# Graph-and-expert network on one core: lookup masks and one-hot matrices of the first edge layer kept in DRAM and loaded by the second

### Which function is being tuned?

```python
def reference(x, src, dst, edge_type_64, ...):
    edge_index = jnp.stack([src, dst])
    x = x + _L0_gnn_ref(_layernorm(x, axis=-1), edge_index, ...)
    x = x + _L0_ffn_ref(_layernorm(x, axis=-1)[None], ...)[0]
    x = x + _L1_gnn_ref(_layernorm(x, axis=-1), edge_index, edge_type_64, ...)
    x = x + _L1_ffn_ref(_layernorm(x, axis=-1)[None], ...)[0]
    return x

# first graph layer (8 heads of 32)
h_src = h[src]; h_dst = h[dst]
alpha = leaky_relu(einsum(h_src, a_src) + einsum(h_dst, a_dst))
alpha = segment_softmax(alpha, dst)
agg = segment_sum(h_src * alpha[:, :, None], dst)

# second graph layer (4 heads of 64)
mod_k = K[src] + 0.2 * rel_w[edge_relations][:, None, :]
scores = einsum('ehd,ehd->eh', Q[dst], mod_k) / D ** 0.5
w = segment_softmax(scores, dst)
agg = segment_sum(w[:, :, None] * V[src], dst)
```

### What does the change do?

The first edge layer stores each `to_dst` mask (512 KB a batch, bf16) and each group of four `of_dst` one-hots (256 KB, f32) to two new DRAM tensors, and makes a mask or a one-hot over an old one only after the old one's store has landed. The second layer loads `to_dst`, `of_dst` and the one-hot of a lot's first node from there; `to_typ` is still made by VectorE. The making of `of_dst` on VectorE and ScalarE, and of `to_dst` and `node0` on VectorE, is gone there. GpSimd adds 3 steps of 16 in place of 5, and VectorE the others. Two small fills move from GpSimd to VectorE.

```diff
+    k.step_to = dram("step_to", [P, STEPS * P], BF16)
+    k.step_of = dram("step_of", [P, STEPS, P], F32)
...
+    kept = [sem(f"one_hots_kept{j}") for j in two]
+    PER_BATCH = 16 * (1 + GROUPS)
...
+    def wait_kept(eng, m):
+
+        if m >= 0:
+            eng.wait_ge(kept[m % 2], PER_BATCH * (m // 2 + 1))
...
+        def keep_one_hots(m):
+            sp.wait_ge(masks_ready, m + 1)
+            sp.dma_start(k.step_to[:, m * BATCH * P:(m + 1) * BATCH * P], to_dst[m % R][:, :]).then_inc(kept[m % 2], 16)
+            for q in range(GROUPS):
+                sp.wait_ge(hot_ready, m * GROUPS + q + 1)
+                at = m * BATCH + q * GROUP
+                sp.dma_start(k.step_of[:, at:at + GROUP, :], of_dst[q][:, :, :]).then_inc(kept[m % 2], 16)
+
+        for m in ring:
             load_rel(m)
             load_cut(m)
-            if m == R:
-                sp.dma_start(bias[:, :], a["L0_gnn_bias"].partition_broadcast(P)).then_inc(bias_in, 16)
+        sp.dma_start(bias[:, :], a["L0_gnn_bias"].partition_broadcast(P)).then_inc(bias_in, 16)
+        for m in range(BATCHES):
+            if m + R < BATCHES:
+                sp.wait_ge(diff_ready, m + 1)
+                load_rel(m + R)
+                load_cut(m + R)
+            keep_one_hots(m)
+        for m in (BATCHES - 2, BATCHES - 1):
+            wait_kept(sp, m)
 
...
         def hot(m, q):
             at = m * BATCH + q * GROUP
             wait(v, summed, at - BATCH + GROUP)
+            wait_kept(v, m - 1)
...
         def masks(m):
             if m >= BATCHES:
                 return
-            act.wait_ge(rel_in[m % R], 16 * (m // R + 1))
+            act.wait_ge(steps_in[m % R], 32 * (m // R + 1))
+            wait_kept(act, m - R)
...
-    by_pool = [t for t in range(TAIL) if t % BATCH in (1, 3, 7, 9, 13)]
+    by_pool = [t for t in range(TAIL) if t % BATCH in (3, 7, 13)]
...
@@ -1198,33 +1215,56 @@
     def _(sp):
         def load_labels(h):
             b = h % 2
-            steps = slice(h * CHUNK, (h + 1) * CHUNK)
-            sp.dma_start(to_dst[b][:, :], k.step_rel[steps, :].rearrange("s e -> (s e)").partition_broadcast(P)
-                         ).then_inc(rel_in[b], 16)
+            sp.dma_start(to_dst[b][:, :], k.step_to[:, h * CHUNK * P:(h + 1) * CHUNK * P]).then_inc(labels_in[b], 16)
             if b:
                 return
             for half in two:
                 steps = slice((h + half) * CHUNK, (h + half + 1) * CHUNK)
                 sp.dma_start(to_typ[h // 2 % 2][half * F:(half + 1) * F, :],
                              k.step_typ[steps, :].rearrange("s e -> (s e)").partition_broadcast(F)
-                             ).then_inc(rel_in[b], 16)
+                             ).then_inc(labels_in[b], 16)
+            m = h * CHUNK // LONG
+            if h * CHUNK % LONG == 0:
+                wait(sp, summed, m * LONG - 2 * LONG)
+                sp.dma_start(node0[m % 2][:, :], k.step_of[0, m * LONG, :].partition_broadcast(H)
+                             ).then_inc(labels_in[b], 16)
+
+        def load_hots(g):
+            wait(sp, summed, (g - GROUPS + 1) * GROUP)
+            sp.dma_start(of_dst[g % GROUPS][:, :, :], k.step_of[:, g * GROUP:(g + 1) * GROUP, :]
+                         ).then_inc(hot_in[g % GROUPS], 16)
...
         for h in two:
             load_labels(h)
         for m in two:
             load_cut(m)
-        for h in range(2, CHUNKS):
-            sp.wait_ge(looked, (h - 1) * CHUNK_PAIRS)
-            load_labels(h)
-            m = h * CHUNK // LONG
-            if h * CHUNK % LONG == LONG // 2 and m >= 2:
-                sp.wait_ge(diff_ready, m - 1)
-                load_cut(m)
+        for g in range(GROUPS):
+            load_hots(g)
+
+        def slot_of_labels(h):
+            return (h - 1) * CHUNK_PAIRS - PAIRS2 - 2
+
+        def slot_of_hots(g):
+            return ((g - GROUPS + 1) * GROUP + FIRST_SUM - 2) // QP
+
+        h, g = 2, GROUPS
+        while h < CHUNKS or g < STEPS // GROUP:
+            if h < CHUNKS and (g == STEPS // GROUP or slot_of_labels(h) <= slot_of_hots(g)):
+                sp.wait_ge(looked, (h - 1) * CHUNK_PAIRS)
+                load_labels(h)
+                m = h * CHUNK // LONG
+                if h * CHUNK % LONG == LONG // 2 and m >= 2:
+                    sp.wait_ge(diff_ready, m - 1)
+                    load_cut(m)
+                h += 1
+            else:
+                load_hots(g)
+                g += 1
...
-        pool.memset(run[:, 0:1], NEG).then_inc(filled, 1)
-        pool.memset(back[:, :], NEG).then_inc(filled, 1)
...
-        def hot(m, q):
-            at = m * LONG + q * GROUP
-            wait(v, summed, at + GROUP - GROUPS * GROUP)
-            v.tensor_tensor(of_dst[q % GROUPS][:, :, :], k.iota_row[:, :].unsqueeze(1).to_broadcast([P, GROUP, P]),
-                            k.rel_col[:, at:at + GROUP].unsqueeze(2).to_broadcast([P, GROUP, P]), ALU.is_equal
-                            ).then_inc(hot_ready, 1)
-
         def masks(h):
-            b, m = h % 2, h * CHUNK // LONG
-            v.wait_ge(rel_in[b], (16 if b else 48) * (h // 2 + 1))
-            if h * CHUNK % LONG == 0:
-                c.inc(v.tensor_scalar(node0[m % 2][:, :], k.iota_row[0:H, :], to_dst[b][0:H, 0:1], None,
-                                      ALU.is_equal))
-            if b == 0:
-                typ = to_typ[h // 2 % 2]
-                c.inc(v.tensor_scalar(typ[:, :], typ[:, :], typ_no[:, 0:1], None, ALU.is_equal))
-                c.wait()
-            v.tensor_scalar(to_dst[b][:, :], to_dst[b][:, :], k.iota_col[:, 0:1], None, ALU.is_equal
-                            ).then_inc(masks_ready, 1)
+            v.wait_ge(*labels_of(h))
+            typ = to_typ[h // 2 % 2]
+            v.tensor_scalar(typ[:, :], typ[:, :], typ_no[:, 0:1], None, ALU.is_equal).then_inc(masks_ready, 1)
...
+        c.link(v.memset(run[:, 0:1], NEG))
+        c.link(v.memset(back[:, :], NEG))
...
-                    hot(m, 3)
-                elif q == 13 and more:
-                    hot(m, 5)
                 if q == 0:
                     score_reduce(m, PAIRS2 - 1)
                 elif more:
                     score_reduce(m + 1, q - 1)
-                if q == 0 and m:
-                    hot(m - 1, 7)
-                elif q == 1:
+                if q == 1:
                     ends_of_steps(m, made)
...
-                if q % 4 == 1 and (m + 1) * LONG // CHUNK + q // 4 + 1 < CHUNKS:
-                    masks((m + 1) * LONG // CHUNK + q // 4 + 1)
+                ahead = (m + 1) * LONG // CHUNK + q // 4 + 1
+                if q % 8 == 5 and ahead < CHUNKS:
+                    masks(ahead)
...
-        def hot(m, q):
-            at, made = m * LONG + q * GROUP, 5 * scalar_no(m, q)
-            wait(act, summed, at + GROUP - GROUPS * GROUP)
-            for j in range(GROUP):
-                act.activation(of_dst[q % GROUPS][:, j, :], k.iota_row[:, :], ACT.Abs, scale=-1.0,
-                               bias=k.rel_col[:, at + j:at + j + 1]).then_inc(scalar_hot, 1)
-            act.wait_ge(scalar_hot, made + GROUP)
-            act.activation(of_dst[q % GROUPS][:, :, :], of_dst[q % GROUPS][:, :, :], ACT.Relu, scale=-1.0,
-                           bias=k.ones[:, 0:1]).then_inc(scalar_hot, 1)
...
-        hot(0, 0)
-        hot(0, 2)
...
-                pe.wait_ge(masks_ready, h + 1)
+                pe.wait_ge(masks_ready, h // 2 + 1)
+                pe.wait_ge(*labels_of(h))
...
-            if s % GROUP == 0 and by_scalar(m, q):
-                pe.wait_ge(scalar_hot, 5 * (scalar_no(m, q) + 1))
-            elif s % GROUP == 0:
-                pe.wait_ge(hot_ready, m * HOTS + q // 2 + 1)
+            if s % GROUP == 0:
+                g = t // GROUP
+                pe.wait_ge(hot_in[g % GROUPS], 16 * (g // GROUPS + 1))
```

More of the change, by code:

```diff
@@ L708, in edges_first @@
     filled = sem("filled")
-    rel_in = [sem(f"rel_in{b}") for b in ring]
-    cut_in = [sem(f"cut_in{b}") for b in ring]
+    steps_in = [sem(f"steps_in{b}") for b in ring]
     rows_in = [sem(f"rows_in{b}") for b in ring]
@@ L751, in load_rel @@
             sp.dma_start(rel[m % R][:, :], k.step_rel[m * BATCH:(m + 1) * BATCH, :].rearrange("s e -> (s e)")
-                         .partition_broadcast(P)).then_inc(rel_in[m % R], 16)
+                         .partition_broadcast(P)).then_inc(steps_in[m % R], 16)
         def load_cut(m):
             sp.dma_start(cut[m % R][:, :], k.step_cut8[m * BATCH:(m + 1) * BATCH, :, :].rearrange("s h e -> (s h) e")
[L756 to L760, removed]
+                         ).then_inc(steps_in[m % R], 16)
+        def keep_one_hots(m):
[6 more added lines that the diff above has]
+        for m in ring:
             load_rel(m)
             load_cut(m)
-            if m == R:
-                sp.dma_start(bias[:, :], a["L0_gnn_bias"].partition_broadcast(P)).then_inc(bias_in, 16)
```

(31 more changed lines are left out.)

### What does the profiler show before the change?

How to read it: one execution, slowest core, us unless ns; L and a number is a source line. 1 busy time by engine, 2 the same in 40 slices (tenths; PEclk the granted TensorE clock), 3 DMA queues, 4 the chain that set the end, 5 groups by cost and what they waited for, 6 DMA issues and landing times. The chain is left out here.

```text
span 1968.9 us, 29222 instructions
## 1 busy us (share of the span) xinstructions
PE 1369.7 (70%) x7038; PEld 951.1 (48%) x7038; DVE 1469.7 (75%) x3724; ACT 1038.9 (53%) x3518; POOL 1052.8 (53%) x1131
## 2 busy tenths in 40 slices
PE   5346666566566579998957778787877888663286
PEld 4224444344344557775534555555555554452165
DVE  5468889888888923547778999999999997676043
ACT  2435555555654442332514888878888888231032
POOL 2377777777773000003167777777777776100554
PEclk9767778778777679998977988989989888775598
DMA  5744444444442055002477766766767673215564
GB/s 121 198 131 130 141 130 127 141 129 128 141 127 60 1 172 205 1 1 86 160 232 221 204 199 198 202 189 194 202 202 199 199 205 115 84 57 110 188 192 126
DMA packets 141111, 287.85 MB, mean 146 GB/s; under 512 B 25507, under 2 KB 66977, under 8 KB 140821
## 3 DMA queue, kind: packets, MB, share of 16 engines
q0 software_dynamic: 58192, 175.85, 31.1%
q1 hardware_dynamic: 82758, 110.13, 19.2%
HBM read 241.17 MB, written 48.86 MB: 147 GB/s over the span
## 5 line engine op out<-in xcount | busy, mean ns | idle before, releaser
L775 POOL DMA_INDIRECT e_rows<-h_rows,src_col x416 | 413.6, 994 | 127.0 <-issue 122.1
L1245 POOL DMA_INDIRECT e_rows<-kv_rows,src_col x320 | 308.6, 964 | 99.2 <-issue 58.3
L1019 PE MATMUL e_sum<-e_rows,e_of_dst 128*128 128x264 f32 x832 | 293.9, 495 | 85.8 <-DVE e_rows L865 71.7
L1486 ACT ACTIVATE e_rows<-e_rows 128x64 f32<-128x64 f32 x1152 | 289.0, 336 | 0.3
L1565 PE MATMUL e_query<-q,e_to_dst 128*128 x1248 | 215.6, 309 | 93.4 <-DVE e_rows L1313 70.6
L1019 PEld LDWEIGHTS e_sum<-e_rows,e_of_dst 128*128 128x128 f32 x832 | 175.9, 239 | 128.6 <-DVE e_rows L865 79.2
L1606 PE MATMUL e_sum<-e_rows,e_of_dst 128*128 128x260 f32 x640 | 205.1, 447 | 1.5 <-DVE acc L1401 0.7
L1565 PEld LDWEIGHTS e_query<-q,e_to_dst 128*128 128x128 bf16 x1248 | 124.6, 104 | 149.6 <-issue 108.2
L946 ACT ACTIVATE e_rows<-e_rows 128x32 f32<-128x32 f32 x832 | 181.0, 305 | 0.1
L1401 DVE TENSOR_TENSOR acc<-acc,e_sum 128x260 f32 x299 | 125.9, 421 | 55.5 <-PE e_sum L1606 23.8
L1606 PEld LDWEIGHTS e_sum<-e_rows,e_of_dst 128*128 128x128 f32 x640 | 122.1, 214 | 29.1 <-DVE acc L1401 10.8
(11 more groups left out here) (420 smaller groups left out, 2932.4 us busy)
## 6 DMA issues: line engine op xcount, KB each, us to landing
sorted_rows<-zeros SPq DMA_DIRECT2D x1, 14560.0 KB
rows<-sorted_rows SPq DMA_DIRECT2D x56, 260.0 KB, 2.9
e_rel<-step_rel SPq DMA_DIRECT2D x26, 512.0 KB, 4.1
e_to_dst<-step_rel SPq DMA_DIRECT2D x52, 256.0 KB, 3.9
e_rows<-h_rows,src_col POOLq DMA_INDIRECT x416, 2.8
e_to_typ<-step_typ SPq DMA_DIRECT2D x52, 128.0 KB
e_rows<-kv_rows,src_col POOLq DMA_INDIRECT x320, 3.8
kv_rows<-kv SPq DMA_DIRECT2D x5, 768.0 KB, 3.5
```

Of the source, the lines that this page charges most:

```text
L775: pool.indirect_dma_start(out=g[t // BATCH % R][:, t % BATCH, :], out_offset=None, in_=k.h_rows[:, :], in_offset=bass.IndirectOffsetOnAxis ...
L1019: pe.matmul(psm[t % NB], of_dst[q][:, s % GROUP, :], g[m % R][:, s, :], start=True, stop=True).then_inc(summed, 1)
L1245: pool.indirect_dma_start(out=rows_at(t, 1)[:, 0, :], out_offset=None, in_=k.kv_rows[:, :], in_offset=bass.IndirectOffsetOnAxis(ap=k.src_c ...
L1486: ins = act.activation(x, x, ACT.Copy, scale=row[:, plo + h:plo + h + 1])
```

### What were the times without the change?

| what | value |
|---|---|
| time, median of 3 runs | 1969.44 us (1969.09 to 1969.87) |
| profiled execution: its own time, its span | 1970.59 us, 1968.9 us |
| mean granted TensorE clock | 0.818 |
| busy share PE, PEld, DVE, ACT, POOL | 70%, 48%, 75%, 53%, 53% |
| DMA over the span | 287.85 MB, mean 146 GB/s |

### Faster or slower?

Change in run time: -2.5%.

| | median us | runs |
|---|---|---|
| kernel before | 1969.09 | 1962.95 to 1969.87, 5 runs |
| changed kernel | 1920.74 | 1912.22 to 1922.74, 5 runs |

The ratio is 0.9747, with a 95% interval of 0.9725 to 0.9769: 48 us less. The profiled execution of the changed kernel took 1912.22 us (span 1910.5 us), the shortest of its five, so its trace shows about 10 us more of a gain than the median.

The account below looks back on a forecast made before the run. VectorE and GpSimd were taken to pace the second edge layer; about 0.1 us less a step over some 380 steps gives about 40 us, against nothing or 3 us more in the first layer: 1932 us, range 1900 to 1962.

Parts of the forecast that it names:

- the engines that pace the layer: Second edge layer: VectorE falls from 1.46 to about 1.35 us a step, GpSimd from 1.51 to about 1.41.
- VectorE's work a step: Second edge layer: without one-hots (39.5 us) and masks (26.0), plus some 19 us of additions, 1.46 becomes about 1.35 us.
- that the handoffs stay: Second edge layer: handoffs between engines remain, so some 380 steps gain 0.1 us each, about 40 us.
- The first layer: First edge layer, paced by its gathers: 41 MB more stores raise DMA to about 0.67, costing nothing or 3 us.
- The way to the other side: At DMA share 0.9, delayed gathers make VectorE wait for rows, eating the 40 us: 1985 us; chance of slower 0.11.
- The forecast of the share: Second edge layer: loads of 64 KB a step, 26.6 MB in all, raise the DMA share from 0.70 to about 0.9.

### Why was the prediction right, and where it was too small?

**What made the kernel faster.** VectorE sets the pace of the second edge layer, and it was relieved of making one-hots and masks there. With this work put back (49 one-hot groups and 52 masks), and GpSimd and ScalarE left with their relief, the kernel took 1970.9 us, 1.0009 of the time before (0.9992 to 1.0025), against 1920.7 us of the changed kernel: the whole gain of 48 us went. With ScalarE's one-hots put back, 109 us of its busy time, and 14.4 MB of loads less, the time was 1919.0 us, so this relief of ScalarE gave nothing that shows.

**GpSimd is the second limit, and comes into play only after VectorE.** The prediction called VectorE and GpSimd together the engines that pace the layer, GpSimd with 1.51 us a step. That figure takes the whole idle time before a gather for GpSimd's own, though 28.5 of its 99.2 us were waits for TensorE's sums. In a steady 400 us from the middle of the layer (1100 to 1500 us, 254 steps) of the kernel before, GpSimd's gathers (187.6 + 57.8 us), its additions (58.9) and the pause called issue before the gathers (30.5 + 12.0) come to 347 us, 1.37 us a step, against 1.45 of VectorE's work: GpSimd did not yet set the pace. With 5 additions of 16 on GpSimd again, the loads alone took 1937.8 us: 31 us of the gain without the move, 17 us more with it. The move alone, in the kernel before, took 1974.2 us, 5.5 us slower. So the two parts don't add up: while VectorE is full, work handed to it costs; once it has room, GpSimd's additions hold it up (34.2 us of waiting in 400 us with 5 of 16, 3.3 with 3), and taking them over pays.

**VectorE's work a step.** Predicted was a fall from 1.46 to about 1.35 us a step. The steady stretch shows 1.453 and 1.346, so this step held.

**The step that was too small: that the handoffs stay.** The prediction took off VectorE's work, some 40 us, kept its idle time as it was, allowed 3 us for the first layer and so came to 1932 us, a gain of 37 where 48 was measured. In the trace the pace fell from 1.575 to 1.439 us a step, by 0.136, and 0.029 of that is idle time that went: in 400 us, VectorE's waits for TensorE's sums fell from 10.7 to 0.6 us and those for GpSimd's additions from 9.9 to 3.3. Waits in front of its own last addition (7.8 to 14.4 us) and for gathered rows (0 to 2.4) took back a part. Over the roughly 380 steps of the prediction, 0.136 us makes 52 us, near the 54 us by which the layer's last sum came earlier in the traces. But this trace is of an execution some 10 us shorter than the two medians give, and its 0.029 us (11 us over 380 steps) may be high by that: in the profile with ScalarE's one-hots put back (1924.86 us, the longest of its four) VectorE's work was 1.349 us a step and its idle time 0.111 in place of 0.122, or 4 us. So the waits gave 11 us in one profile and 4 in the other, and their share of the 48 us is not settled more closely. What shortened the wait for the sums was not isolated: in 400 us it was 4.0 us with GpSimd's additions moved alone and 2.1 with the loads alone. The granted clock of TensorE rose from 0.89 to 0.97 in that stretch, but with the additions moved alone, and with VectorE's work put back, it was 0.92 and the pace was still 253 and 254 steps in 400 us, so the rise to 0.92 gave nothing while VectorE's work stood ahead of it.

**The first layer.** Nothing to 3 us were expected; its last sum came at 650.9 us instead of 651.8, with GpSimd's gathers at 412.9 us busy and 123.6 in issue as before. The stores raised the DMA share from 0.40 to 0.61 in 170 to 690 us (0.67 was forecast), and gathers landed 3.3 us after their issue instead of 2.8; VectorE's waits for them did not grow (56.4 us before and 47.2 after, in 100 to 690 us).

**The way to the other side did not open.** The second layer's loads raised the DMA share from 0.70 to 0.84, not 0.9, at 264 GB/s. Gathers landed after 4.3 us instead of 3.8, and VectorE's waits for rows grew only from 6.7 to 10.4 us over the layer: in the steady stretch of the changed kernel a gather was issued 5.8 to 12.2 us before VectorE first used its rows (median 8.2, counted in the order of the steps), under 6 steps where the prediction took some 8, and still early enough to land half a microsecond later. The forecast of the share was high because it divided by a full rate of 283 GB/s, and the changed kernel gives 264/0.84 = 314; the bytes were near (64 KB a step over 416 steps make 27.3 MB, not 26.6).

### What carries over to other kernels?

Where two engines stand close to each other (1.45 and 1.37 us of own time a step here), an edit to one of them, tried by itself, can show the wrong sign: moving additions to VectorE cost 5.5 us alone and gave 17 us once VectorE had room. Count the pace of a stretch by a once-a-step instruction, and split each engine's step into work and waiting: here, taking work from the busiest engine gave that work (0.107 us a step) and some of its waits on top (0.011 to 0.029). Operands made from the same indices in two layers can be stored once and loaded, if the DMA share of the second has room (0.70 rose to 0.84 here) and the loads are asked for early enough.

### What did the runs show of the hardware that was not expected?

The same one-hot instruction of VectorE (128x512, two operands in SBUF) took 0.67 to 0.72 us in the first layer each time, but up to 1.62 us in the second. The timeline of the kernel before shows the long and the short form with GpSimd's addition beside each (start, duration in us):

```profile
1307.67 1.60 DVE L1283 TENSOR_TENSOR e_of_dst<-iota_row,rel_col 128x512 f32<-128x512 f32 x1
...
1307.96 0.74 POOL L1258 TENSOR_TENSOR acc<-acc,e_taken 128x260 f32 x1
...
1343.61 0.68 DVE L1283 TENSOR_TENSOR e_of_dst<-iota_row,rel_col 128x512 f32<-128x512 f32 x1
...
1344.08 0.81 POOL L1258 TENSOR_TENSOR acc<-acc,e_taken 128x260 f32 x1 [0.36 <-ACT e_taken L1523]
...
1494.52 0.68 DVE L1283 TENSOR_TENSOR e_of_dst<-iota_row,rel_col 128x512 f32<-128x512 f32 x1
...
1494.70 1.10 POOL L1258 TENSOR_TENSOR acc<-acc,e_taken 128x260 f32 x1 [0.48 <-ACT e_taken L1523]
```

Where an addition of GpSimd started 0.29 us after the one-hot's recorded start, the one-hot took 1.60 us; where it started 0.47 us after, the one-hot took 0.68 us and the addition 0.81 in place of 0.74. Of the 49 one-hots of this layer in the trace before, 11 took over 1 us, and each of the 11 overlapped a tensor_tensor of GpSimd (10 of them an addition). The recorded starts alone do not tell which of the two takes longer: in the last pair the addition started only 0.18 us after the one-hot, and it was the addition that was long, 1.10 us, while the one-hot took 0.68. Over the layer the mean was 807 ns before, 933 ns with GpSimd's 3 of 16 alone and 954 ns with VectorE's work put back, so that fewer additions on GpSimd did not mean shorter one-hots. Together the 49 took 6 to 13 us more than at 0.68 us each; in the kernel before it was 6 us, which the change took away with the one-hots. The Trainium skill, "SBUF — State Buffer", section "Who interferes with whom", says that a VectorE instruction with two inputs in SBUF contends with a GpSimd instruction that reads SBUF, since its second input comes through a read interface that both share; the long cases here agree with it. VectorE's additions to the accumulator, with one input in PSUM, took 419 to 421 ns in all the kernels.
